# An expert stage with 15 shared tiles before the routed ones and 6 after, and the weights' maximum taken within the scatter

### What does this kernel compute?

```python
def _experts_mlp(x, g, W1, b1, W2, b2):
    xn = _rmsnorm(x, g)
    h = jnp.einsum('btc,ech->bteh', xn, W1) + b1
    h = jax.nn.gelu(h, approximate=False)
    return jnp.einsum('bteh,ehc->btec', h, W2) + b2
...
h_s = _experts_mlp(u, g_shared, W1_s, b1_s, W2_s, b2_s).sum(axis=-2)
scores = jax.nn.sigmoid(u @ centroids)
gpk, i_topk = jax.lax.top_k(scores, K)
gk = gpk / scores.sum(axis=-1, keepdims=True)
routed_all = _experts_mlp(u, g_routed, W1_r, b1_r, W2_r, b2_r)
routed_topk = jnp.take_along_axis(routed_all, i_topk[..., None], axis=2)
h_r = (gk[..., None] * routed_topk).sum(axis=-2)
return u + h_s + h_r
```

### What does the change do?

EARLY goes from 16 to 15, so six shared tiles come after the routed ones. The eight weight splits then lie in seven tiles: tile 8 takes expert 0, tile 9 takes experts 1 and 2, tiles 10 to 14 take one each. The scatter has three row buffers in place of two, and the maximum over partitions is called after the send of block 30. The list that says after which late unit which group is added is laid out for twelve units.

```diff
...
@@ -1248,7 +1248,7 @@
     return w[:, part % KD * HID:(part % KD + 1) * HID]
 
 
-EARLY = 16
+EARLY = 15
 
 
 def experts(nc, A, T, w1s, w2s, w1r, w2r, out):
@@ -1261,12 +1261,13 @@
     U_ROUTED, U_LATE = SHARED * EARLY, SHARED * EARLY + NT
     UNITS = U_LATE + SHARED * LATE
     SPLIT = EXPERTS
-    assert EARLY == 2 * EXPERTS and NT % 2 == 0
+    TWICE = SPLIT + 1
+    assert EARLY == 2 * EXPERTS - 1 and NT % 2 == 0
 
     LAST_BLOCKS = TT - BLK * (GROUPS - 1)
-    ITEMS = [EARLY, 0, 1, EARLY + 1, 2, 3, 4, EARLY + 2, 5, 6, 7, 8, EARLY + 3, 9, 10, 11, 12, EARLY + 4, 13, 14, 15]
-    AFTER = {2: (0, 1), 3: (2, 3), 4: (4, 5, 6), 5: (7, 8), 6: (9, 10, 11), 7: (12, 13), 8: (14, 15, 16), 9: (17, 18, 19), 10: (20,)}
-    assert sorted(ITEMS) == list(range(GROUPS)) and LATE == 5
+    ITEMS = [EARLY, 0, 1, EARLY + 1, 2, 3, 4, EARLY + 2, 5, 6, EARLY + 3, 7, 8, 9, EARLY + 4, 10, 11, 12, EARLY + 5, 13, 14]
+    AFTER = {2: (0, 1), 3: (2, 3), 4: (4, 5), 5: (6, 7), 6: (8, 9), 7: (10, 11), 8: (12, 13), 9: (14, 15), 10: (16, 17), 11: (18, 19), 12: (20,)}
+    assert sorted(ITEMS) == list(range(GROUPS)) and LATE == 6
     late = lambda k: ITEMS[k] >= EARLY
     blocks = lambda k: LAST_BLOCKS if ITEMS[k] == GROUPS - 1 else BLK
     nth_early = lambda k: sum(not late(m) for m in range(k))
@@ -1281,7 +1282,8 @@
         hh = [sb(f"f_hh{i}", [P, HJ, TILE], F16) for i in range(2)]
         hl = [sb(f"f_hl{i}", [P, HJ, TILE], F16) for i in range(2)]
         done = sb("f_out", [P, BLK, D])
-        sent = sb("f_sent", [P, 2, D])
+        SRING = 3
+        sent = sb("f_sent", [P, SRING, D])
 
         arena = sb("f_arena", [P, Weights.PARTS, HID])
         raw = [arena[:, n] for n in range(Weights.PARTS)]
@@ -1289,14 +1291,14 @@
         quarter = arena[:].rearrange("p n (q b d) -> p (n q) b d", b=BLK, d=D)
         part = [quarter[:, n] for n in range(2)]
         ya, yb = [[quarter[:, 2 + 2 * n + w] for n in range(YRING)] for w in range(2)]
-        sums = [done[:], sent[:]]
+        sums = [done[:], sent[:, 0:BLK]]
         pair = [ctx.enter_context(nc.psum_tensor(f"f_ps{i}", [P, 2, TILE], F32)) for i in range(4)]
         y_ps = ctx.enter_context(nc.psum_tensor("f_y", [P, BLK, D], F32))
         t_ps = ctx.enter_context(nc.psum_tensor("f_t", [P, KD, TILE], F32))
         S = {n: sem(n) for n in ("row_in base_in b2_in x_turned xh_ready xl_ready h_done gelu_done h_ready staged "
                                  "y_done y_ready stored first_added added").split()}
-        scattered = [sem(f"scattered{i}") for i in range(2)]
-        xr_in = [sem(f"sc_in{i}") for i in range(2)]
+        scattered = [sem(f"scattered{i}") for i in range(SRING)]
+        xr_in = [sem(f"sc_in{i}") for i in range(SRING)]
         part_in = [sem(f"c_part_in{i}") for i in range(2)]
         base_late = [sem(f"c_base_in{i}") for i in range(2)]
         y_in = [sem(f"c_y_in{i}") for i in range(YRING)]
@@ -1348,14 +1350,17 @@
                     tile(t)
                 R.load(sp, 0, True)
                 tile(SPLIT)
-                with sp.Fori(SPLIT + 1, EARLY - 1) as t:
-                    R.load(sp, t - SPLIT, True)
+                R.load(sp, 1, True)
+                tile(TWICE)
+                R.load(sp, 2, True)
+                with sp.Fori(TWICE + 1, EARLY - 1) as t:
+                    R.load(sp, t - SPLIT + 1, True)
                     tile(t)
                 t = EARLY - 1
-                R.load(sp, t - SPLIT, True)
+                R.load(sp, t - SPLIT + 1, True)
                 sp.wait_ge(S["x_turned"], t + 1)
-                for q in range(2):
-                    sp.wait_ge(scattered[q], 32 * len(range(q, TT, 2)))
+                for q in range(SRING):
+                    sp.wait_ge(scattered[q], 32 * len(range(q, TT, SRING)))
                 load(T["xg"][0:TILE, :])
                 store(T["part"][(t - 1) * TILE:t * TILE, :], t - 1)
                 sp.wait_ge(S["stored"], 16 * t)
@@ -1533,7 +1538,7 @@
 
                 def high(e):
                     def parts(u):
-                        for part in range(u * PER, (u + 1) * PER):
+                        for part in range(Weights.PARTS) if u is None else range(u * PER, (u + 1) * PER):
                             R.high(act, e, part)
                     return parts
 
@@ -1548,8 +1553,9 @@
                 with act.Fori(2, SPLIT) as t:
                     shared_tile(t, SHARED * t)
                 shared_tile(SPLIT, SHARED * SPLIT, high(0))
-                with act.Fori(SPLIT + 1, EARLY) as t:
-                    shared_tile(t, SHARED * t, high(t - SPLIT))
+                shared_tile(TWICE, SHARED * TWICE, lambda u: high(1 + u)(None))
+                with act.Fori(TWICE + 1, EARLY) as t:
+                    shared_tile(t, SHARED * t, high(t - SPLIT + 1))
                 with act.Fori(0, NT) as r:
                     routed_unit(r, U_ROUTED + r, EARLY + r)
                 for i in range(LATE):
@@ -1641,8 +1647,9 @@
                     shared_tile(t, SHARED * t, largest(t))
                 R.find_largest(dve)
                 shared_tile(SPLIT, SHARED * SPLIT, low(0))
-                with dve.Fori(SPLIT + 1, EARLY) as t:
-                    shared_tile(t, SHARED * t, low(t - SPLIT))
+                shared_tile(TWICE, SHARED * TWICE, lambda u: low(1 + u)(None))
+                with dve.Fori(TWICE + 1, EARLY) as t:
+                    shared_tile(t, SHARED * t, low(t - SPLIT + 1))
 
                 def routed_unit(r, v, n, t):
                     hidden(n, v, T["scale_r"])
@@ -1676,25 +1683,28 @@
             @block.gpsimd
             def _(g):
                 def fetch(t):
-                    q = t % 2
-                    if t >= 2:
-                        g.wait_ge(scattered[q], 32 * (t // 2))
+                    q = t % SRING
+                    if t >= SRING:
+                        g.wait_ge(scattered[q], 32 * (t // SRING))
                     g.dma_start(sent[:, q], T["xn"][t * P:(t + 1) * P, :]).then_inc(xr_in[q], 16)
 
                 def send(t):
-                    q = t % 2
-                    g.wait_ge(xr_in[q], 16 * (t // 2 + 1))
+                    q = t % SRING
+                    g.wait_ge(xr_in[q], 16 * (t // SRING + 1))
                     for which in range(2):
                         g.indirect_dma_start(T["xg"][:, :], bass.IndirectOffsetOnAxis(ap=T["slot"][:, which, t:t + 1], axis=0),
                                              sent[:, q], None, bounds_check=NT * TILE - 1).then_inc(scattered[q], 16)
+                AHEAD = 1
+                for t in range(AHEAD):
+                    fetch(t)
                 for t in range(TT):
-                    fetch(t)
-                    if t >= 1:
-                        send(t - 1)
-                send(TT - 1)
-                for q in range(2):
-                    g.wait_ge(scattered[q], 32 * len(range(q, TT, 2)))
-                R.reduce(g)
+                    if t + AHEAD < TT:
+                        fetch(t + AHEAD)
+                    send(t)
+                    if t == TT * 3 // 4:
+                        R.reduce(g)
+                for q in range(SRING):
+                    g.wait_ge(scattered[q], 32 * len(range(q, TT, SRING)))
                 g.wait_ge(S["stored"], 16 * FIRST_LATE)
                 for k in range(GROUPS):
                     q = k % YRING
```

### What did one profiled run look like?

The page is one execution under the profiler, slowest core; times in us unless marked ns, Lnnn a source line. Parts: engine busy times, 40 slices in busy tenths (PEclk is TensorE's granted clock), DMA queues, the critical chain, the costliest instruction groups (busy, mean ns, idle before and its releaser), DMA issues.

```text
span 1974.5 us, 47443 instructions
## 1 busy us (share of the span) xinstructions
PE 1675.7 (85%) x16147; PEld 1399.3 (71%) x16211; DVE 1356.0 (69%) x2702; ACT 828.5 (42%) x1647; POOL 717.2 (36%) x656
## 2 busy tenths in 40 slices
PE   0729999999999994376999159999999999999987
PEld 0616767767676772365888148888989999999876
DVE  0459889898988985786777057765555555565676
ACT  1005555555555552433443046554444444343422
POOL 0077676776767672542434500000000000000376
PEclk9859999999999996557999679999999999999998
DMA  7630100100010013244665234331111111111365
GB/s 189 199 118 5 44 26 23 43 23 26 23 43 26 23 43 105 92 145 152 210 207 181 88 104 135 123 107 48 48 48 48 48 48 48 48 48 48 111 190 178
DMA packets 124140, 170.86 MB, mean 87 GB/s; under 512 B 11948, under 2 KB 108540, under 8 KB 123868
## 3 DMA queue, kind: packets, MB, share of 16 engines
q1 hardware_dynamic: 114252, 143.34, 22.4%
q0 software_dynamic: 9840, 26.88, 4.3%
HBM read 102.81 MB, written 67.37 MB: 86 GB/s over the span
## 4 chain that ended last, share of the span: by engine, by line
PE 36%; issue 9%; POOL 7%; DMA 1%; DVE 1%; POOLq 0%; ACT 0%; DVEq 0%; ACTq 0%
PE f_ps L1442 6%; PE f_ps L1443 6%; PE f_ps L1444 6%; PE f_y L1456 6%; PE f_y L1455 6%; PE f_y L1454 6%; POOL slot_rows L1688 4%; POOL f_arena L1710 2%; PE f_t L1430 1%; POOL f_sent L1682 1%; DMA f_arena<-y_rows,slot 1%; DMA out_dram<-f_arena 0%; DVE f_arena L1610 0%; DVE w1r L1242 0%; DMA f_sent<-xn_rows 0%
## 5 line engine op out<-in xcount | busy, mean ns | idle before, releaser
L1710 POOL DMA_INDIRECT f_arena<-y_rows,slot x82 | 86.7, 1057 | 731.1 <-DMA y_rows<-f_out 703.3
L620 POOL TENSOR_TENSOR kbd<-qk,head_of 128x1312 f16<-128x1312 f16 x130 | 305.5, 2370 | 121.5 <-DVE qk L670 121.5
L1523 ACT ACTIVATE f_hf<-f_ps,b1T_r,scale_r 128x256 f32<-128x256 f32 x384 | 196.0, 561 | 303.5 <-PE f_ps L1444 303.5
L1523 ACT ACTIVATE f_hf<-f_ps,b1T_s,scale_s 128x256 f32<-128x256 f32 x336 | 171.4, 561 | 242.3 <-PE f_ps L1444 202.3
L1442 PE MATMUL f_ps<-f_xh,w1s 128*128 128x256 f16 x672 | 185.1, 275 | 65.5 <-DVE f_xl L1562 65.5
L1442 PE MATMUL f_ps<-f_xh,w1r 128*128 128x256 f16 x768 | 209.3, 273 | 1.2 <-issue 1.2
L1444 PE MATMUL f_ps<-f_xh,w1r 128*128 128x256 f16 x768 | 209.3, 273 | 0.0
L1454 PE MATMUL f_y<-w2r,f_hh 128*128 x768 | 209.3, 273 | 0.0
L1443 PE MATMUL f_ps<-f_xl,w1r 128*128 128x256 f16 x768 | 209.3, 273 | 0.0
L1455 PE MATMUL f_y<-w2r,f_hh 128*128 x768 | 209.3, 273 | 0.0
L1456 PE MATMUL f_y<-w2r,f_hl 128*128 x768 | 209.3, 273 | 0.0
(11 more groups left out here) (299 smaller groups left out, 3995.8 us busy)
## 6 DMA issues: line engine op xcount, KB each, us to landing
f_arena<-in_L_ffn_W_r_dram SPq DMA_DIRECT2D x64, 512.0 KB, 4.7
slot_rows<-attn_zeros SPq DMA_DIRECT2D x16, 784.0 KB, 3.3
f_rows<-slot_rows SPq DMA_DIRECT2D x48, 256.0 KB, 2.6
y_rows<-f_out SPq DMA_DIRECT2D x48, 256.0 KB
f_rows<-xn_rows SPq DMA_DIRECT2D x21, 256.0 KB, 5.0
xn_rows<-r_xn SPq DMA_DIRECT2D x41, 128.0 KB, 1.7
base_rows<-r_h SPq DMA_DIRECT2D x41, 128.0 KB, 1.7
f_sent<-xn_rows POOLq DMA_DIRECT2D x41, 128.0 KB, 2.4
```

Source lines behind the costliest of these rows:

```text
L620: last = g.tensor_tensor(kbd[q][:, part], qk[q][:, 1, part].unsqueeze(1).to_broadcast([P, HG, SEQ]), head_of[:].unsqueeze(2).to_broadcast( ...
L1523: last = act.activation(hf[p % 2][:, j2, :], pair[p][:, j2, :], ACT.Gelu, bias=bias_of(2 * p + j2), scale=scale[:, 1:2])
L1710: g.indirect_dma_start(y[q][:, b], None, T["y"][:, :], bass.IndirectOffsetOnAxis(ap=T["slot"][:, which, t:t + 1], axis=0), bounds_check=NT ...
```

### How long did it take before?

| what | value |
|---|---|
| median of three runs | 1979.81 us (1979.26 to 1980.16) |
| the profiled execution: its own time / span of its trace | 1976.28 us / 1974.5 us |
| TensorE busy over the span | 1675.7 us (85%) |
| VectorE busy over the span | 1356.0 us (69%) |
| GpSimd busy over the span | 717.2 us (36%) |
| first send of the scatter begins | 906.83 us |
| TensorE busy between 1100 and 1140 us | 0.00 of 40 us |
| TensorE busy between 1400 and 1600 us (routed tiles) | 200.00 of 200 us |
| the late part's gathers, first and last begin | 1851.8 and 1965.2 us |

### What happened to the run time?

The kernel now needs 4.5% less time.

With the change the kernel takes 1891.61 us (median of four runs, 1889.7 to 1892.23) where the kernel before takes 1979.53 us beside it (1978.88 to 1980.16). The ratio is 0.9554, with a 95% interval of 0.9538 to 0.9571, so 87.9 us are gone.

What follows compares the result with a forecast made beforehand. The expert stage was taken as bound by TensorE, except where something starves it. Sum: 1979.8 - 65.7 (wait and restart) - 21.3 (moved tile) + 4 (tail) + 2 (double split) = 1898.8 us, range 1890 to 1911.

Steps and rivals of the forecast that it cites:

- the credit for the lost wait: Before the routed tiles: calling the maximum behind the 31st of 41 sends removes TensorE's whole 63.7 us wait for scales.
- The 6.4 us from the last send's end to the scale work: GpSimd to VectorE: 6.4 us added to the maximum's input at 1075.1 us, so its result is there at about 1082.
- About 2 us of slow matmuls at the restart: TensorE after the wait for the scales: about 2 us of slow matmuls go together with the 63.7 us.
- The moved tile: 21.3 us out of the early part, 4 us more in the late part: Shared tile moved from early to late part: saves 21.3 us early, costs 4 us late, its work fitting beside the gathers.
- 2 us for two experts' splits in one tile: Tile with two experts' splits: about 5 us more VectorE work per unit, about 1 us showing twice, 2 us in all.
- the tail: End of the late part: 4 us added for a less favourable tail, the 82 gathers ending nearly when they did.
- The one in which the maximum inside the scatter holds up GpSimd or VectorE: Scatter: maximum slows GpSimd or holds up VectorE, sixth late tile costs 21 us plus gather waits; about 1985 us; slower 0.02.
- The one in which the sixth late tile is paid in full: Late part: milder rival in which only the sixth late tile is paid in full, ending near 1912 us; no chance of its own.

### Why was the prediction right in its number and credited the wrong part of the change?

The forecast was 1898.8 us, the measured time 1891.6 us, inside the range of 1890 to 1911.

**The main cause.** The gain of 87.9 us has two parts. The larger is TensorE's wait of 63.7 us for the routed weights' scales, with a slow restart behind it. What removed it was the third scatter buffer: put into the kernel before by itself it took the time from 1981.8 to 1911.4 us (ratio 0.9645, interval 0.9623 to 0.9668) and left 0.6 us of that wait. The smaller is the shared tile moved beside the gathers: together with the double split and the new list of additions, but without the buffer and the moved call, it took the time to 1957.1 us (ratio 0.9873, interval 0.9849 to 0.9896).

**The step that went wrong: the credit for the lost wait.** The forecast reasoned that at the old pace of 5.8 us a block the 31st send comes at about 1083 us, that three buffers only make it sooner, and that the call's new place takes the whole wait away. Its own terms already spoke against the new place alone: 1083 and the 6.4 us up to the scale work are 1089.4 us, 4 us after VectorE asks at 1085.5. And the pace was an average over two stretches. In the trace of before the first sends of neighbouring blocks lie 6.1 us apart up to the 31st block, while the DMA engines moved 197 GB/s (910 to 1090 us), and 4.9 us apart after it, while they moved 78 GB/s (1093 to 1142 us), so the 31st block's second send ran from 1092.04 to 1093.0 us. TensorE too was idle in most of the second stretch, and no run shows apart what made the blocks faster there.

With the call moved and two buffers left, the maximum began at 1096.6 us, TensorE still waited 14.6 us and the kernel took 1928.4 us. With the call left in its old place and three buffers, 41 blocks went out in 163 us (4.0 us each in place of 5.8), the scatter was issued by 1069 us, before the maximum's input was there at 1075 us, and TensorE waited 0.6 us. With both, GpSimd reached the call at 1029 us and idled there for 46.9 us. Taking the move back out of the changed kernel left it at 1890.2 us; taking the third buffer back out brought 14.1 us of the wait back and took it to 1911.8 us. So the prediction had the right wait and the right size, and gave the credit to the part that adds nothing beside the other.

**The 6.4 us from the last send's end to the scale work.** The forecast added them to the input's time. In the kernel before the gap is 6.4 us; after the change the maximum began 0.14 us after its input was made (1075.57 to 1075.71 us). About 6 us of the gap stand ahead of the wait for the input and ran while GpSimd was idle anyway. They follow an instruction of the call on GpSimd's sequencer; with the call moved and two buffers this is its row, with the shortest, median and longest duration in ns and the starts of the first and the last of four:

```profile
L1170 POOLq MODIFY_POOL_CONFIG  x4: 6/22/32, 772.4 to 1090.9; - x4
```

The last one starts at 1090.9 us and the maximum at 1096.58 us, 5.7 us on, though its input had been there for nearly 24 us. In the changed kernel the last one starts at 1029.1 us, long before the input. The Trainium skill, in "GPSIMD Engine Reference", section "Instruction dispatch", says that the first call of a freshly loaded GpSimd function pays a load of about 6 us (5.95 measured) that no instruction in the profile shows. The traces agree: idle gaps of 5.97 to 6.05 us wherever the input was ready, and where GpSimd arrived 6 us or more before the input, the maximum began 0.14 to 0.26 us after it. This is a reason to let such a call wait for its data rather than reach it late.

**About 2 us of slow matmuls at the restart.** It holds. These are stretches of the kernel before, just after the stall; the columns are the stretch, its length, the busy time of TensorE (with the number of matmuls), weight load, VectorE, ScalarE and GpSimd, TensorE's granted clock, the DMA engines' share and GB/s.

```profile
1159.00:1163.20 4.20, 3.84 (x20) 2.76 (x21) 2.61 (x3) 1.85 (x3) 0.00 (x0) 0.53 0.26 80
1163.20:1167.00 3.80, 3.80 (x37) 3.42 (x35) 3.14 (x6) 2.52 (x6) 0.00 (x0) 1.00 0.75 257
```

After 64 us without a matmul TensorE got a clock of 0.53 (about 1.2 of 2.4 GHz) and did 20 matmuls in 3.84 us; at the full clock it did 37 in 3.80 us. The 20 would take 2.1 us there, so the restart cost about 1.8 us. The Trainium skill, in "TensorE: Matmul & The Clock Gate", section "What's actually happening", names the same two clocks, the lower one as that of an idle array; the rows agree.

**The moved tile: 21.3 us out of the early part, 4 us more in the late part.** The mechanism was right. Before, the late part ran at the gathers' pace: with half the gathers left out its second to fourth tiles ended 22 us apart in place of 27.1 to 27.5, and the kernel took 1961.1 us in place of 1978.7. A sixth tile beside the same 82 gathers therefore cost almost nothing: the late part went from 126.8 us for five tiles to 127.7 us for six, about six times the 21.3 us of an undisturbed tile, so the term of 4 us was 0.9.

**2 us for two experts' splits in one tile.** TensorE's waits for VectorE in that whole stretch, 1080 to 1235 us, sum to 0.8 us, of which 0.6 us follow the scale work and not the double split. VectorE had the room, and the term was near nothing.

**The sum again,** between the two spans: 63.1 us of wait (63.7 less 0.6), 1.8 us of restart, 21.3 us of tile, less 0.9 us: 85.3 us, where the spans differ by 84.4. The medians differ by 3.5 us more than the spans; the profiled execution of the kernel before, at 1976.28 us, lay 3 us below the runs it stands for. With the measured terms in it, the forecast's sum from 1979.8 us gives 1894.5 us; 3.1 us of its error were the tail and 2 us the double split.

**The rivals.** The one in which the maximum inside the scatter holds up GpSimd or VectorE has no part in the outcome with three buffers: VectorE began the scales with no idle time, and the ten remaining sends ended at 1116.7 us. The one in which the sixth late tile is paid in full comes to 1916 us by the forecast's own terms (1898.8 + 21.3 - 4), not to 1912; neither is what was measured.

### What carries over to other kernels?

In a ring of two buffers that are loaded and then sent, each load waits for the landing of the send just issued (here 102.1 us in all, 14.6 us with three buffers); look at who ends the issuing engine's idle time before moving anything around it. When two parts of a change can each remove the same wait, try each alone, since their gains do not add: here 70 us and 53 us alone, and the call's move nothing beside the buffer. A stage that runs at the pace of one engine's gathers is a place to put another engine's work.

### What did the runs show of the hardware that was not expected?

GpSimd's first maximum over partitions after a stretch of indirect sends begins 5.97 to 6.05 us after the last send even when its input is long ready, but 0.14 us after its input was made when GpSimd had come to it 46.9 us early. And GpSimd's two indirect sends and one load for each 128-row block went on at 3.9 to 4.0 us a block beside the weight loads; the 5.8 us of before came from the two buffers, as the kernel before with a third one shows, and were no limit of the queue.
